# x + attention of the nodes, made in the output part instead of by way of DRAM

### Which function is being tuned?

```python
def _layernorm(x, axis=-1, eps=1e-05):
    m = jnp.mean(x, axis=axis, keepdims=True)
    v = jnp.var(x, axis=axis, keepdims=True)
    return (x - m) / jnp.sqrt(v + eps)
...
h = relu(_layernorm(x))
# attention: over the edges (src, dst), 4 heads of 16
q, k, v = h[src] @ Wq, h[dst] @ Wk, h[dst] @ Wv
e = exp(clip(sum_over_head(q * k), -10, 10))
x = x + segment_sum(e * v, src) / (segment_sum(e, src) + 1e-8)
h = relu(_layernorm(x))
# sage, two layers: agg is the mean of h[src] over the edges into a node
def sage_conv(h, Wl, b, Wr):
    return agg(h) @ Wl + b + h @ Wr
x = x + sage_conv(relu(sage_conv(h, W1l, b1, W1r)), W2l, b2, W2r)
```

### What was edited?

`x1_dram` and the chunks are gone from the sage part. The output part loads each unit's x into `xa` and its `att_sums` into a ring `ta` of five tiles, and VectorE makes x + attention ahead of the unit's statistics. The sage norm of the edges subtracts the mean with a VectorE operation (`centre`) into `x_mid`, and ScalarE then scales without a bias. Scatters of sage follow the gathers by 4 rounds, not 3. The keys of the edges are loaded by SyncE and ScalarE at once, each in three pieces. (`scaled` and `mid` are defined and not used.)

```diff
 # sync, at the start (and the same for dst on ScalarE's queue)
-            for key, given in ((src_key, src), (dst_key, dst)):
-                flat = key[:].rearrange("p a b -> p (a b)")
-                if key is src_key:
-                    sp.wait_ge(s_fill, 2)
-                sp.dma_start(flat[0:P - 1, :], given[0:(P - 1) * COLS].rearrange("(p c) -> p c", c=COLS)).then_inc(s_keys, 16)
-                sp.dma_start(flat[P - 1:P, 0:last], given[(P - 1) * COLS:E].rearrange("(p c) -> p c", p=1)).then_inc(s_keys, 16)
+            flat = src_key[:].rearrange("p a b -> p (a b)")
+            sp.wait_ge(s_fill, 1)
+            for a, z in ((0, WHOLE), (WHOLE, P - 1)):
+                sp.dma_start(flat[a:z, :], src[a * COLS:z * COLS].rearrange("(p c) -> p c", c=COLS)).then_inc(s_keys, 16)
+            sp.dma_start(flat[P - 1:P, 0:last], src[(P - 1) * COLS:E].rearrange("(p c) -> p c", p=1)).then_inc(s_keys, 16)
 # sync, beside sage
-            for c in range(ROUNDS):
-                if c + NB - 1 < ROUNDS:
-                    if c:
-                        sp.wait_ge(stored[(c - 1) % NB], ((c - 1) // NB + 1) * 16)
-                    load_x(c + NB - 1)
-                    load_sums(c + NB - 1)
-                sp.wait_ge(x1_ready, c + 1)
-                sp.dma_start(x1_chunks[c - 1] if c else x1_t, chunk_rows(xb[c % NB], c)).then_inc(stored[c % NB], 16)
...
+            def load_att(s):
+                if s >= NT:
+                    sp.wait_ge(shift_ready, s - NT + 1)
+                sp.dma_start(unit_rows(ta[s % NT], s).rearrange("p r w -> p (r w)"), unit_of(att_sums, s)).then_inc(att_in[s % NT], 16)
...
 # sync, each unit of the output part
+                if s + NT - 1 < ALL:
+                    load_att(s + NT - 1)
                 if s + X_AHEAD < ALL:
-                    load_x1(s + X_AHEAD)
+                    load_x(s + X_AHEAD)
 # gpsimd, sage
-                if i >= LEAD:
-                    scatter_agg(i - LEAD)
-            for i in range(ROUNDS - LEAD, ROUNDS):
+                if i >= NB:
+                    scatter_agg(i - NB)
+            for i in range(ROUNDS - NB, ROUNDS):
 # vector, a round of sage (the part for the nodes)
-                n_sum = mark(V.tensor_scalar(zn[:], sums_n[:, :, D:W], 1e-8, None, ALU.add))
-                n_inv = mark(V.reciprocal(zn[:], zn[:]))
-                n_mul = mark(V.tensor_tensor(by_head(sums_n[:, :, 0:D]), by_head(sums_n[:, :, 0:D]), bcast(zn[:], HD), ALU.mult))
-                V.tensor_tensor(xb[n], xb[n], sums_n[:, :, 0:D], ALU.add).then_inc(x1_ready, 1)
...
+            def centre(of, to, n):
+                return V.scalar_tensor_tensor(out=to, in0=bcast(mean2[:, 0:n], D), scalar=-0.5, in1=of, op0=ALU.mult, op1=ALU.add)
...
+                centre(x1_e[:], x_mid[i % 2], TILES).then_inc(xm_ready, 1)
                 compare(b)
-                dve.wait_ge(rstd_ready, b + 1)
-                V.scalar_tensor_tensor(out=shift_e[:], in0=mean2[:, 0:TILES].unsqueeze(1).broadcast_to([P, 2, TILES]), scalar=0.5,
-                                       in1=rstd[:, 0:2 * TILES].rearrange("p (a t) -> p a t", a=2),
-                                       op0=ALU.mult, op1=ALU.mult).then_inc(shift_e_ready, 1)
                 target(b)
 # vector, each unit of the output part
             def node_statistics(s):
-                dve.wait_ge(x1_in[s % NX], 16 * (s // NX + 1))
+                dve.wait_ge(att_in[s % NT], 16 * (s // NT + 1))
+                sums_n = ta[s % NT]
+                link(V.tensor_scalar(zn[:], sums_n[:, :, D:W], 1e-8, None, ALU.add))
+                link(V.reciprocal(zn[:], zn[:]))
+                link(V.tensor_tensor(by_head(sums_n[:, :, 0:D]), by_head(sums_n[:, :, 0:D]), bcast(zn[:], HD), ALU.mult))
+                dve.wait_ge(x_in[s % NX], 16 * (s // NX + 1))
+                link(V.tensor_tensor(xa[s % NX], xa[s % NX], sums_n[:, :, 0:D], ALU.add))
                 dve.wait_ge(rstd_ready, OUT + s)
                 statistics(xa[s % NX], R8, True)
```

More of the change, by code:

```diff
@@ L13 @@
 PAD_KEY = N + TILES * P
+WHOLE = P - 16
 TABLE = -(-(PAD_KEY + 1) // (ROUNDS * P // 4)) * (ROUNDS * P // 4)
 EPS = 1e-5
[L18 to L21, removed]
 NB = 4
@@ L27 @@
 ZA = TABLE * D // (ROUNDS * P)
-assert COLS == ROUNDS * TILES and FULL + 1 == ROUNDS and FULL * CHUNK + TAIL * ROWS == N
+assert COLS == ROUNDS * TILES
 assert TABLE * W % (ROUNDS * P) == 0 == TABLE * D % (ROUNDS * P)
@@ L51 @@
 X_AHEAD = 8
+NT = 5
 AHEAD = 30
@@ L85, in gnn_kernel @@
         agg_sums = nc.dram_tensor("agg_sums", [TABLE, D], fp32).ap()
-        x1_dram = nc.dram_tensor("x1_dram", [N, D], fp32).ap()
         key_dram = nc.dram_tensor("key_dram", [2 * COLS, P], fp32).ap()
@@ L93, in gnn_kernel @@
         zeros = work[:, :]
+        mid = work[:, 0:R8 * D].rearrange("p (r d) -> p r d", d=D)
         eps = sb("eps", [P, 1])
@@ L172, in gnn_kernel @@
         sum_row = ring(sb, "sum_row", [P, TILES], i32)
[L174 to L180, removed]
+        stats = sb("stats", [P, R8, 6])
+        mean2 = sb("mean2", [P, R8])
+        diff = sb("diff", [P, R8])
+        ssq = sb("ssq", [P, R8])
+        ssq2 = sb("ssq2", [P, R8])
+        logv = sb("logv", [P, R8])
+        rstd = sb("rstd", [P, R8])
         shift = sb("shift", [P, R8])
-        shift_e = sb("shift_e", [P, 2, TILES])
         both_r = two(sb, "both_r", [P, TILES])
@@ L185, in gnn_kernel @@
         weight = sb("weight", [P, TILES, HEADS])
-        got = ring(sb, "got", [P, TILES * 2 * D])
-        x_pair = [t[:].rearrange("p (j e d) -> p j e d", e=2, d=D) for t in got]
+        got_all = sb("got", [P, NB * TILES * 2 * D])
+        got = [got_all[:, n * TILES * 2 * D:(n + 1) * TILES * 2 * D] for n in range(NB)]
+        ta = [t[:, n * R8 * W:(n + 1) * R8 * W].rearrange("p (r w) -> p r w", w=W) for t, m in ((work, 2), (got_all, NT - 2)) for n in range(m)]
+        x_pair = [t.rearrange("p (j e d) -> p j e d", e=2, d=D) for t in got]
         att_got = [t[:, 0:TILES * W].rearrange("p (t w) -> p t w", w=W) for t in got]
@@ L192, in gnn_kernel @@
         gT = two(sb, "gT", [P, 4 * P])
-        h_pair = gT[1][:].rearrange("p (j e d) -> p j e d", e=2, d=D)
+        h_mid, h_pair = (t[:].rearrange("p (j e d) -> p j e d", e=2, d=D) for t in gT)
+        x_mid = [t[:, :, 0, :] for t in (h_mid, h_pair)]
         hT = catT[0]
@@ L200, in gnn_kernel @@
         z_inv = sb("z_inv", [P, TILES, HEADS])
-        x1_e = [sb("x1_e", [P, TILES, D]), q_sb]
+        x1_e = sb("x1_e", [P, TILES, D])
         h_e = two(sb, "h_e", [P, TILES, D])
         msg = h_e
-        zn = sb("zn", [P, ROWS, HEADS])
+        zn = sb("zn", [P, R8, HEADS])
         area = sb("area", [P, (NX + 2 * NB) * R8 * D])
-        assert NB * ROWS * (D + W) <= (NX + 2 * NB) * R8 * D
-        xb = [area[:, n * ROWS * D:(n + 1) * ROWS * D].rearrange("p (r d) -> p r d", d=D) for n in range(NB)]
-        tb = [area[:, NB * ROWS * D + n * ROWS * W:NB * ROWS * D + (n + 1) * ROWS * W].rearrange("p (r w) -> p r w", w=W) for n in range(NB)]
         HALF = R8 * D
@@ L246, in gnn_kernel @@
         vals_ready, kept_x, kept_h = sem("vals_ready"), sem("kept_x"), sem("kept_h")
[L247 to L251, removed]
+        xm_ready, he_ready = sem("x_centred"), sem("h_edge_ready")
+        x_in, att_in = [sem(f"x_in{n}") for n in range(NX)], [sem(f"att_in{n}") for n in range(NT)]
         agg_in = ring(sem, "agg_in")
@@ L257, in gnn_kernel @@
         last_out = [sem(f"last_added{n}") for n in range(NX)]
-        def chunk_of(t):
-            return t[0:FULL * CHUNK, :].rearrange("(c p r) w -> c p (r w)", p=P, r=ROWS), \
-                t[FULL * CHUNK:N, :].rearrange("(p r) w -> p (r w)", r=ROWS)
         def unit_of(t, u):
@@ L350, in _, with load_x @@
             assert begun == UNITS + 1
[L352 to L370, removed]
-            for c in range(ROUNDS):
-                if c + NB - 1 < ROUNDS:
-                    if c:
-                        sp.wait_ge(stored[(c - 1) % NB], ((c - 1) // NB + 1) * 16)
-                    load_x(c + NB - 1)
-                    load_sums(c + NB - 1)
-                sp.wait_ge(x1_ready, c + 1)
-                sp.dma_start(x1_chunks[c - 1] if c else x1_t, chunk_rows(xb[c % NB], c)).then_inc(stored[c % NB], 16)
-            for n in range(NB):
-                sp.wait_ge(stored[n], 16 * len(range(n, ROUNDS, NB)))
-            def load_x1(s):
+            def load_x(s):
                 if s >= NX:
@@ L389, in load_x1 @@
                         sp.wait_ge(last_out[s % NX], 16 * ((s - NX - DIRECT - KEPT) // NX + 1))
-                sp.dma_start(unit_rows(xa[s % NX], s).rearrange("p r d -> p (r d)"), unit_of(x1_dram, s)).then_inc(x1_in[s % NX], 16)
+                sp.dma_start(unit_rows(xa[s % NX], s).rearrange("p r d -> p (r d)"), unit_of(x, s)).then_inc(x_in[s % NX], 16)
+            def load_att(s):
+                if s >= NT:
+                    sp.wait_ge(shift_ready, s - NT + 1)
```

(64 more changed lines are left out.)

### Where does the old version spend its time?

One profiled execution on the slowest core, in us unless ns is written; L12 is line 12 of the kernel. 1 busy time (PEld: TensorE's weight loads), 2 busy tenths in 40 slices (PEclk: granted clock), 3 DMA queues, 4 the chain that ended last, 5 costly groups with the idle time before them and its releaser, 6 DMA issues. The chain is left out here.

```text
span 2377.7 us, 29913 instructions
## 1 busy us (share of the span) xinstructions
PE 1450.4 (61%) x8164; PEld 1124.5 (47%) x8164; DVE 1166.5 (49%) x5383; ACT 1082.2 (46%) x2993; POOL 1853.1 (78%) x1462
## 2 busy tenths in 40 slices
PE   2466666666666653333333333349998899888884
PEld 1344454444444442332323233236787777776563
DVE  4365545565665645555554555524543433443441
ACT  3457552222222212222222222249976666666993
POOL 6778877777777776888888888867778878776787
PEclk9778777888898875555555555569999999999997
DMA  8944444444444446756656566456655555555799
GB/s 296 342 96 107 93 93 95 99 112 98 105 106 98 106 103 161 199 151 156 169 154 170 148 164 157 101 110 182 169 112 100 92 94 100 95 94 90 127 233 146
DMA packets 312686, 322.33 MB, mean 136 GB/s; under 512 B 210908, under 2 KB 215266, under 8 KB 312520
## 3 DMA queue, kind: packets, MB, share of 16 engines
q1 hardware_dynamic: 177560, 229.28, 29.4%
q0 software_dynamic: 120416, 65.25, 25.1%
q10 hardware_dynamic: 14544, 25.90, 3.5%
HBM read 175.46 MB, written 144.82 MB: 135 GB/s over the span
## 5 line engine op out<-in xcount | busy, mean ns | idle before, releaser
L965 PE MATMUL bank<-h_e,same 128*128 128x64 f32 x1960 | 345.7, 354 | 445.1 <-ACT h_e L907 443.4
L965 PEld LDWEIGHTS bank<-h_e,same 128*128 128x128 f32 x1960 | 332.3, 266 | 454.4 <-ACT h_e L907 452.6
L452 POOL DMA_INDIRECT got<-in_x,x_rows x352 | 341.3, 970 | 116.3 <-issue 100.6
L463 POOL DMA_INDIRECT agg_sums<-sums,dst_row x196 | 337.6, 1722 | 78.7 <-issue 59.2
L463 POOL DMA_INDIRECT out<-sums,dst_row x196 | 311.3, 1588 | 90.2 <-issue 89.6
L463 POOL DMA_INDIRECT att_sums<-sums,sum_row x196 | 313.9, 1601 | 68.7 <-issue 58.3
L1062 PE MATMUL bank<-catT,w 128*128 128x512 f32 x490 | 267.0, 628 | 55.4 <-ACT catT L927 53.1
L939 ACT ACTIVATE area<-area,shift,rstd 128x64 f32<-128x64 f32 x784 | 269.3, 429 | 0.5 <-DVE shift L776 0.5
L1075 PEld LDWEIGHTS bank<-w2r,gT 128*128 128x128 f32 x1568 | 209.6, 196 | 91.9 <-issue 69.5
L452 POOL DMA_INDIRECT got<-att_sums,src_key x196 | 201.5, 1028 | 62.1 <-issue 54.9
L839 ACT COPY sums<-bank 128x256 f32<-128x256 f32 (+1 forms) x147 | 55.4, 377 | 422.5 <-PE bank L965 320.3
(11 more groups left out here) (137 smaller groups left out, 2771.0 us busy)
## 6 DMA issues: line engine op xcount, KB each, us to landing
att_sums<-work SPq DMA_DIRECT2D x49, 552.5 KB
area<-att_sums SPq DMA_DIRECT2D x48, 544.0 KB, 5.3
agg_sums<-work SPq DMA_DIRECT2D x49, 520.0 KB, 2.9
key_row<-key_dram ACTq DMA_DIRECT2D x98, 256.0 KB, 4.8
area<-x_dram SPq DMA_DIRECT2D x97, 256.0 KB, 4.4
area<-agg_sums SPq DMA_DIRECT2D x97, 256.0 KB, 4.9
area<-in_x SPq DMA_DIRECT2D x48, 512.0 KB, 4.1
x_dram<-area SPq DMA_DIRECT2D x48, 512.0 KB, 2.8
```

What stands on the lines that cost most here:

```text
L452: pool.indirect_dma_start(out=to, out_offset=None, in_=table, in_offset=bass.IndirectOffsetOnAxis(ap=row, axis=0)).then_inc(s, 16)
L463: pool.indirect_dma_start(out=table, out_offset=bass.IndirectOffsetOnAxis(ap=row_of(j), axis=0), in_=values[:, j, :], in_offset=None, comp ...
L965: ins = T.matmul(to[:, i * width:(i + 1) * width], same[b % 2][:, pieces(j) + i * P:pieces(j) + (i + 1) * P], values[:, j, :], start=(j == ...
```

### How fast was the old version?

| | before |
| --- | --- |
| median of 3 runs | 2374.13 us (2372.23 to 2375.22) |
| the profiled execution | 2379.48 us, span 2377.7 us |
| PE, DVE, ACT busy | 1450.4, 1166.5, 1082.2 us |
| POOL busy | 1853.1 us (78%), 1462 instructions |
| HBM read, written | 175.46 MB, 144.82 MB |

### What happened to the run time?

Slower: a run takes 1.4% more time than it did.

The changed kernel takes 2405.27 us (median of 4, 2400.62 to 2407.32) where the kernel before took 2374.68 in the same runs: a ratio of 1.0138, 95% interval 1.0113 to 1.0163. It is 1.4% slower. The profiled execution has a span of 2401.8 us, 24.1 longer than the one before.

What follows compares the result with a forecast made beforehand. GpSimd was taken to bound the sage part and pace the output rounds with edges. The sum was 2374 - 34 (start and sage) + 17 + 4 (stretching) + 3 (dependence) = 2364 us, range 2332 to 2392.

Steps and rivals of the forecast that it cites:

- 34 us off the start and the sage part: Start and sage part: 32 us saved in sage and 2 us at the start for the keys.
- 24 us in the output part: Output part: added cost of 17 us over 49 units, 4 us beside the last ones and 3 us from dependence.
- The loads of the sums fit beside DMA queues that are 0.55 busy: Output part: the added loads fit beside the DMA queues' existing traffic; no time was added for them.
- GpSimd paces the rounds with edges: Output part: GpSimd fills 195 of 200 us, with 121 gaps of 0.30 us, so it sets the pace.
- The stretching of scatters by VectorE's added operations: Output part: about 0.35 us for a unit's halves, 17 us over 49 units, perhaps 4 more beside the last ones.
- VectorE's dependence on ScalarE: Output units without edges: 1.8 us of added work just fills VectorE's 1.76 us wait; dependence costs 0 to 0.3 us a unit, 3 in all.
- a term for VectorE's operations alone: Last units of the output part: VectorE's added operations cost perhaps 4 us.
- The start: Start of the kernel: the change to loading the keys saves 2 us.
- sage 25.6, not 32: Sage part: 32 us saved by shorter scatters and gathers, with comparisons and new centring keeping some stretching.
- The scatters of sage: Sage part: at 1.56 us instead of 1.717, four scatters save 0.63 us a round, 31 us in 49 rounds.
- The gathers: Sage part: shorter gathers give a few us more.
- The prediction's strongest way to a slower kernel: Every unit: longer VectorE chain delays ScalarE and TensorE some 0.6 us; output stretched like sage; 2400 us; slower 0.27.

### Why was the prediction wrong?

It forecast 2364 us, a gain, from 34 us off the start and the sage part against 24 us in the output part. The kernel became slower, 2405.27 us. The first amount held: 7.6 us at the start and 25.6 in sage, 32.5 in all once 0.7 us more in the attention part between them is taken off. The output part cost 56.6 us by the two timelines.

**The main cause: the loads of the sums collide with the landing of a round's last scatter.** GpSimd may begin a round's scatters only when those of the round before have landed. Between two rounds it makes two gathers, and with these the next scatter could not begin before 2.91 us after the end of the last one's issue in any case. Before the change the landing came 1.64 us after that end on the median, and the next scatter began 0.82 us after a landing that it had to wait for; 1.64 and 0.82 are less than 2.91, so the two gathers covered it. With the change the landing came after 2.38 us, 4.91 at the most, and was often not covered. Beside every round of edges SyncE issues the keys, x and the aggregates of a unit, about 256 KB each, and the change puts the unit's sums (272 KB) into the same burst. In 11 of 38 rounds the whole burst went out beside the last scatter, and these hold 22 of the 32 us that GpSimd waited in the 38; before, it waited 7 us there. With the ten last rounds, which have no gathers and where it waited before too, the waits between the first and the last scatter of the output part grew from 31 to 60 us.

With the loads kept and VectorE's added operations left out, the kernel took 2389.25 us with 67 us of such waits; with the operations kept and the loads of the sums left out, 2364.17 us with 31 us; with neither 2348.96 with 36. The loads thus cost about 40 us and the operations about 15. Of the 40 us, 29 lie between the first and the last scatter, where GpSimd waits for landings, and 8 in the last units, where VectorE waits for the sums. The same complete computation, with the loads of the sums, x and the aggregates held back beside the rounds of edges until the scatter had landed, took 2364.38 us: 29 us of waits, a landing after 1.61 us on the median, and scatters of 1596 ns on the mean instead of 1662. Of the 41.5 us that it gained between the first and the last scatter, 30.2 are waits and 12.8 shorter scatters (the gathers took 1.4 more). So in the rounds with edges it is the moment of the burst that costs, not its bytes.

The Trainium skill, page "DMA: Bandwidth & Descriptors", section "Queues, rings and completion order", says that each DMA engine takes turns between its queues, and that a DMA's semaphore is raised by a write that lands only after every earlier write of that DMA engine, across its queues. The trace agrees in so far as a scatter's landing moved from 1.64 to 2.38 us on the median with other queues' loads beside it. The records of the DMA packets, of which a scatter has 128 of 256 bytes, say where the time goes: the last of them starts 1.25 us after the end of the issue before and 1.90 with the change, on the median, and the landing follows about 0.4 us later in both. So the scatter's own packets come late, which speaks for the turns rather than for a late write at the end; no run separates the two rules.

Point by point:

- "The loads of the sums fit beside DMA queues that are 0.55 busy" is the step that failed. It put their cost at nothing; it was 40 us. A mean busy share says that there is room in 200 us, not that there is room in the 3 us in which a landing is awaited. The share after was only 0.62.
- That GpSimd paces the rounds with edges was right before (195 of 200 us filled by its instructions and the gaps between them), and because it was right, a landing that came later than the two gathers had nowhere to hide.
- The stretching of scatters by VectorE's added operations was put at 17 us for the rounds with edges and 4 for the last units. The scatters grew by 14.4 us (1588 to 1662 ns each), and the operations alone cost 15.2 us in the whole kernel. The size held, but not as a price of the operations as such: with the operations alone the scatters grew by 9 us, and with the same operations and the loads held back by 1.6.
- The Trainium skill, page "SBUF — State Buffer", section "Who interferes with whom", says that a VectorE instruction with two inputs in SBUF contends with a GpSimd instruction that reads SBUF. The trace agrees in part: with the added operations alone a scatter took 1635 ns on the mean, with neither operations nor loads 1589, but with the operations and the loads held back only 1596.
- In the units without edges VectorE's dependence on ScalarE was put at 0 to 0.3 us a unit and 3 us on the path. Its period there went from 5.19 us to 5.74 on the mean, 0.55 more, but this was not on the path: GpSimd's first scatter still followed its last gather after 0.30 us, and the 5.2 us lost up to there are longer gathers (113.7 to 119.0 us for 120).
- In the last units the prediction had a term for VectorE's operations alone. The loads were it: VectorE waited there 30 us for the sums, and the stretch from the last scatter to the last add grew by about 8 us with the loads and 2 with the operations.
- At the start and in sage the sum held by luck. The start gave 7.6 us, not 2, and sage 25.6, not 32. The scatters of sage, which were to give 31 us, gave 6.8: the fourth scatter of a round, with the comparisons still beside it, stayed at 1904 ns (1930 before). The gathers gave 10.6 us, and 8.5 came from idle time, which had no term; the wait of 8.6 us before sage's first scatter is gone.
- The prediction's strongest way to a slower kernel named a time near the measured one, 2400 us, by a cause that isn't it: a longer chain on VectorE in every unit and as much stretching in the output part as in sage. With all of VectorE's operations and no loads the kernel took 0.9973 of the time before (0.9957 to 0.9989).

Still open: which of the three loads that were held back must be late, why the last units wait for the sums, and how the 7.6 us at the start divide between the second queue and the split in pieces.

### What carries over to other kernels?

Where an engine waits for a transfer to land before it goes on, look at what other queues issue in those few microseconds, and not at the DMA's mean share: 272 KB more in each unit's burst cost some 29 us of waits for landings, and one wait on SyncE that held the loads back until the landing took back 1.7% of the time. Work that is put between the issue and the landing covers the landing only up to its own length: here two gathers, 2.91 us with the gaps. Fewer bytes in all (271 MB instead of 322) did not make the kernel faster: the sage part, which lost them, gave 25.6 us, and no run here tells what of that is the bytes and what VectorE's operations that left with them.

### What was not expected of the hardware?

- The landing of a round's last scatter, of 128 rows, came from 1.65 to 4.91 us after the end of its issue in the changed kernel, and from 1.51 to 3.31 with the loads held back. The long ones are mostly those with all four loads, about 1 MB, beside the scatter.
- A VectorE operation beside a scatter doesn't always stretch it. The product and the sum of 512 elements a lane lay beside a scatter of 2.06 us in the changed kernel; in the run with held-back loads the scatters have a mean of 1596 ns with the same operations in place (1662 in the changed kernel). In the sage part of the changed kernel the comparisons lay beside the third scatter in 45 of 49 rounds and beside the fourth in 44; the third took 1561 ns on the mean, the fourth 1904. What decides it isn't shown.
- SyncE's issue of one load took 0.34 to 0.53 us in the round shown of the changed kernel, but each of the 13 loads of sums from 2276 us on took 2.38 to 6.20 us. The DMA engines are busy there (1.13 on the mean from 2270 to 2300 us). The share alone doesn't explain it: in the kernel before it is 1.13 there as well, and its loads of x + attention took 0.33 us to issue.
